# Value products of an attention stage in three single passes over high and low parts, and tail preparations spread over tiles

### What does this kernel compute?

```python
def _L0_xattn_ref(x, context, Wq, Wk, Wv, Wout, bout):
...
    sim = jnp.einsum('hid,hjd->hij', qh, kh) * SCALE
    mean = jnp.mean(sim, axis=-1, keepdims=True)
    sim = (sim - mean) * ATTN_MATRIX_SCALE + mean
    attn = jax.nn.softmax(sim, axis=-1)
    out = jnp.einsum('hij,hjd->hid', attn, vh)
...
x = x + _L0_xattn_ref(_layernorm(x, axis=-1), ctx_768, ...)
x = x + _L0_attn_ref(_layernorm(x, axis=-1), ...)
x = x + _L0_ffn_ref(_layernorm(x, axis=-1), ...)
```

### Which lines change?

For tiles 2, 3, 4 and 6 (counted from 0) of each chunk of seven tiles but the last, and tiles 0 to 5 of the last chunk (26 of 49 tiles, `PARTED`), the value product in float32 becomes three passes over rounded parts. ScalarE takes the exponential twice, once rounded into SBUF and once in place in the PSUM bank; VectorE subtracts the two into the low part, and the bank is free only then. Once a chunk ScalarE rounds the values and GpSimd forms their low part. The exponential of the chunk's correction moves from tile 3 to tile 1, the splits of `w1` move by a tile or so, and the preparations stand in eight steps behind eight tiles, in the new function `prepare`. The steps do what the removed block did, in nearly the same order.

```diff
--- before.py
+++ after.py
@@ -58,12 +58,16 @@
 MAX_AT = [None, [None, None, 0, 1], [1, 2, 3, 4]] + [[START[c - 1] + t for t in range(-1, 3)] for c in range(3, NCH)]
 HIGH_AT = [None, None, 0, 4] + [START[c - 3] + 4 for c in range(4, NCH)]
 LOW_AT = [None] * 3 + [START[c - 2] + 2 for c in range(3, NCH)]
-ALPHA_AT = [None, START[1] + 2] + [START[c] + 3 for c in range(2, NCH)]
+ALPHA_AT = [None, START[1] + 2] + [START[c] + 1 for c in range(2, NCH)]
 ADD_AT = [START[1] + 2] + [START[c + 1] + 3 for c in range(1, NCH - 1)]
 SCALE_AT = [None, START[1] + 3] + [START[c] + 5 for c in range(2, NCH)]
+PREPARE_AT = [START[c] + 5 for c in range(2, 7)] + [START[7] + t for t in (2, 4, 5)]
 RW1 = 3
-SPLIT_AT = [13, 17, 20, 24, 27, 31, 34, 38, 41]
-MIDDLE_AT = [n + (3 if i % 2 else 2) for i, n in enumerate(SPLIT_AT)]
+SPLIT_AT = [14, 15, 21, 22, 28, 29, 35, 36, 42]
+MIDDLE_AT = [15, 19, 22, 26, 29, 33, 36, 40, 43]
+PARTED = [START[c] + t for c in range(2, NCH) for t in (range(6) if c == NCH - 1 else (2, 3, 4, 6))]
+WHOLE = [n for n in range(NT) if n not in PARTED]
+VALUES_AT = [START[c] - 1 for c in range(2, NCH)]
 WARM = 10
 
 
@@ -120,6 +124,10 @@
         m_diff = sb("m_diff", [CD + 1, Q])
         alpha = sb("alpha", [CD + 1, Q])
         p32 = [sb(f"p32_{i}", [128, Q]) for i in range(RP)]
+        p_hi = [sb(f"p_hi_{i}", [128, Q], F32R) for i in range(RP)]
+        p_lo = [sb(f"p_lo_{i}", [128, Q], F32R) for i in range(RP)]
+        val_hi = [sb(f"val_hi_{p}", [128, TPC, CD + 1], F32R) for p in range(2)]
+        val_lo = [sb(f"val_lo_{p}", [128, TPC, CD + 1], F32R) for p in range(2)]
         acc = sb("acc", [CD + 1, Q])
 
 
...
@@ -315,6 +327,9 @@
         def max_ps(c):
             return PS[0:CD + 1, 1, :] if c == 0 else PM[0:CD + 1, 0, 0, :]
 
+        def parted_tiles(c):
+            return slice(0, 6) if c == NCH - 1 else slice(2, TPC)
+
         def running(c):
 
             return m_pair[(c + 1) % 2][:, 1, :]
@@ -450,7 +465,17 @@
                 pool.tensor_tensor(w1_part[2][:, e, :], w1_rest[e % 2][:, :], w1_part[1][:, e, :],
                                    ALU.subtract).then_inc(s_wr[1], 1)
 
+            def low_values(c):
+                pool.wait_ge(s_vh, c - 1)
+                if c >= 4:
+                    pool.wait_ge(s_pv, START[c - 1])
+                part = parted_tiles(c)
+                pool.tensor_tensor(val_lo[c % 2][:, part, :], val32[c % RV][:, part, :],
+                                   val_hi[c % 2][:, part, :].bitcast(F32), ALU.subtract).then_inc(s_vl, 1)
+
             for n in range(NT):
+                if n in VALUES_AT:
+                    low_values(VALUES_AT.index(n) + 2)
                 if n in MIDDLE_AT:
                     low_w1(MIDDLE_AT.index(n))
                 if n in LOW_AT:
@@ -514,6 +539,13 @@
                                scale=-1.0).then_inc(s_row, 1)
                 act.activation(m_row[c % 2][:, :], max_ps(c), ACT.Copy).then_inc(s_mb, 1)
 
+            def high_values(c):
+                act.wait_ge(s_cv[c % RV], 16 * (c // RV + 1))
+                if c >= 4:
+                    act.wait_ge(s_pv, START[c - 1])
+                part = parted_tiles(c)
+                act.activation(val_hi[c % 2][:, part, :], val32[c % RV][:, part, :], ACT.Copy).then_inc(s_vh, 1)
+
             def high_w1(e):
                 act.wait_ge(s_w1[e % RW1], 16 * (e // RW1 + 1))
                 act.activation(w1_part[0][:, e, :], w1_in[:, e % RW1, :], ACT.Copy).then_inc(s_wh, 1)
@@ -521,9 +553,19 @@
             max_rows(0)
             for n in range(NT):
                 act.wait_ge(s_sc, n + 1)
-                if n >= RP:
-                    act.wait_ge(s_pv, n - RP + 1)
-                act.activation(p32[n % RP][:, :], PS[:, n % 2, :], ACT.Exp).then_inc(s_ex, 1)
+                if n in PARTED:
+                    i = PARTED.index(n)
+                    if i >= RP:
+                        act.wait_ge(s_pv, PARTED[i - RP] + 1)
+                    act.activation(p_hi[i % RP][:, :], PS[:, n % 2, :], ACT.Exp).then_inc(s_ph, 1)
+                    act.activation(PS[:, n % 2, :], PS[:, n % 2, :], ACT.Exp).then_inc(s_ex, 1)
+                else:
+                    i = WHOLE.index(n)
+                    if i >= RP:
+                        act.wait_ge(s_pv, WHOLE[i - RP] + 1)
+                    act.activation(p32[i % RP][:, :], PS[:, n % 2, :], ACT.Exp).then_inc(s_ex, 1)
+                if n in VALUES_AT:
+                    high_values(VALUES_AT.index(n) + 2)
                 if n == 0:
                     high_part(HIGH_AT.index(n))
                     act.activation(q_hi[1][0:CD, :], q_hi[0][0:CD, :].bitcast(F32), ACT.Copy).then_inc(s_qh, 1)
@@ -650,6 +692,39 @@
                 reduce_block(0, b)
             for b in range(2):
                 reduce_block(1, b)
+            def low_probs(i):
+                dve.wait_ge(s_ex, PARTED[i] + 1)
+                if i >= RP:
+                    dve.wait_ge(s_pv, PARTED[i - RP] + 1)
+                dve.tensor_tensor(p_lo[i % RP][:, :], PS[:, PARTED[i] % 2, :], p_hi[i % RP][:, :].bitcast(F32),
+                                  ALU.subtract).then_inc(s_pl, 1)
+
+            def prepare(step):
+
+                if step == 0:
+                    dve.wait_ge(s_bout, 16)
+                    dve.tensor_tensor(xb[:, :], x_sb[:, :], bout_b[:, :], ALU.add).then_inc(s_dz, 1)
+                if step == 1:
+                    dve.wait_ge(s_aw, 48)
+                    link(dve.tensor_tensor(wn[:, :], nw[:, 0:1], nw[:, 1:2], ALU.mult))
+                    link(dve.tensor_scalar(wmask[:, :], cst[:, C_ML:C_ML + 2], wn[:, 0:1], SD ** -0.5, ALU.mult,
+                                           ALU.mult))
+                if step == 2:
+                    dve.wait_ge(s_fb, 96)
+                    dve.tensor_scalar(bs2_s[:, :], bs2_b[:, :], SHARED, None, ALU.mult).then_inc(s_dz, 1)
+                if step == 3:
+                    dve.tensor_copy(sel_b[:, :], sel_sb[:, :]).then_inc(s_dz, 1)
+                if step == 4:
+                    link(dve.tensor_copy(b1_part[:, :, :], b1_sb[:, :, :]))
+                if step == 5:
+                    link(dve.tensor_tensor(b1_sb[:, :, :], b1_sb[:, :, :], b1_part[:, :, :], ALU.subtract))
+                if step == 6:
+                    for low in (32, 64):
+                        link(dve.tensor_copy(b1_part[low:low + 32, :, :], b1_sb[low:low + 32, :, :]))
+                if step == 7:
+                    dve.tensor_tensor(b1_part[64:96, :, :], b1_sb[64:96, :, :], b1_part[64:96, :, :],
+                                      ALU.subtract).then_inc(s_dz, 1)
+
             for n in range(NT):
                 if n in HIGH_AT and n > 0:
                     if HIGH_AT.index(n) == 3:
@@ -659,6 +734,8 @@
                     add_sums(ADD_AT.index(n))
                 if n in SCALE_AT:
                     scale_sums(SCALE_AT.index(n))
+                if n in PARTED:
+                    low_probs(PARTED.index(n))
                 for c in range(1, NCH):
                     for b in range(QB):
                         if MAX_AT[c][b] == n:
@@ -667,24 +744,8 @@
                                 running_max(c)
                 if n in MIDDLE_AT:
                     middle_w1(MIDDLE_AT.index(n))
-                if n == START[2] + 6:
...
+                if n in PREPARE_AT:
+                    prepare(PREPARE_AT.index(n))
 
             dve.wait_ge(s_am, NCH - 1)
             dve.wait_ge(s_pv, NT)
@@ -896,7 +957,9 @@
                     pe.wait_ge(s_mb, 1)
                 if n == START[1]:
                     pe.wait_ge(s_qh, QB + 1)
-                if n >= 2:
+                if n - 2 in PARTED:
+                    pe.wait_ge(s_pl, PARTED.index(n - 2) + 1)
+                elif n >= 2:
                     pe.wait_ge(s_ex, n - 1)
                 keys = slice(TILE * t, TILE * t + TILE)
                 S = PS[:, n % 2, :]
@@ -916,9 +979,20 @@
                         pe.wait_ge(s_B, c + 1)
                     if c >= 2:
                         pe.wait_ge(s_cb, c - 1)
+                place, first, last = PO[0:CD + 1, c % 2, :], t == 0, t == SIZES[c] - 1
+                if n in PARTED:
+                    i = PARTED.index(n)
+                    pe.wait_ge(s_vl, c - 1)
+                    pe.wait_ge(s_ph, i + 1)
+                    pe.matmul(place, val_lo[c % 2][:, t, :], p_hi[i % RP][:, :], start=first, stop=False)
+                    pe.matmul(place, val_hi[c % 2][:, t, :], p_hi[i % RP][:, :], start=False, stop=False)
+                    pe.wait_ge(s_pl, i + 1)
+                    pe.matmul(place, val_hi[c % 2][:, t, :], p_lo[i % RP][:, :], start=False,
+                              stop=last).then_inc(s_pv, 1)
+                    return
+                i = WHOLE.index(n)
                 pe.wait_ge(s_ex, n + 1)
-                pe.matmul(PO[0:CD + 1, c % 2, :], val32[c % RV][:, t, :], p32[n % RP][:, :], start=(t == 0),
```

(6 more changed lines are left out.)

### What did one profiled run look like?

How to read it: one execution, slowest core, us unless ns; L and a number is a source line. 1 busy time by engine, 2 the same in 40 slices (tenths; PEclk the granted TensorE clock), 3 DMA queues, 4 the chain that set the end, 5 groups by cost and what they waited for, 6 DMA issues and landing times.

```text
span 143.8 us, 2211 instructions
## 1 busy us (share of the span) xinstructions
PE 135.0 (94%) x821; PEld 91.2 (63%) x821; DVE 80.1 (56%) x154; ACT 61.5 (43%) x116; POOL 54.2 (38%) x51
## 2 busy tenths in 40 slices
PE   6889999999999499999999999999999999999992
PEld 2678976666566155666566566665554766669990
DVE  5346156657719996368756826841411667557551
ACT  3183574453473143726553673457445243103400
POOL 8345512545006049088428907564500010010410
PEclk9995599999999977999999999999999999999999
DMA  4999989994302300205203220000000000000000
GB/s 133 351 344 302 237 260 392 315 256 110 99 2 73 97 5 0 73 0 170 62 11 73 97 73 5 2 0 0 0 0 0 0 5 0 0 0 5 5 2 9
DMA packets 5578, 12.81 MB, mean 89 GB/s; under 512 B 960, under 2 KB 1888, under 8 KB 5440
## 3 DMA queue, kind: packets, MB, share of 16 engines
q1 hardware_dynamic: 5280, 12.04, 27.9%
q10 hardware_dynamic: 288, 0.64, 1.5%
HBM read 12.64 MB, written 0.03 MB: 88 GB/s over the span
## 4 chain that ended last, share of the span: by engine, by line
PE 84%; DVE 10%; DMA 3%; issue 1%; POOL 0%; ACT 0%; POOLq 0%
PE PO L920 28%; PE PM L873 8%; PE PS L904 8%; PE PS L908 8%; PE PS L905 8%; PE PM L1063 4%; PE PM L965 3%; DMA x_sb<-in_x 3%; DVE m_pair L617 2%; PE PO L926 2%; PE PM L884 2%; PE PO L1071 1%; PE PS L1071 1%; PE PM L988 1%; DVE bs_s L674 1%
## 5 line engine op out<-in xcount | busy, mean ns | idle before, releaser
L920 PE MATMUL PO<-p,val 128*97 128x512 f32 x98 | 50.9, 604 | 0.0
L526 ACT ACTIVATE p<-PS 128x512 f32<-128x512 f32 x49 | 29.2, 596 | 43.2 <-PE PS L908 43.1
L617 DVE TENSOR_REDUCE m_pair<-PM 128x1 fp32r<-128x896 f32 (+2 forms) x32 | 30.9, 973 | 28.7 <-PE PM L873 28.6
L873 PE MATMUL PM<-ctx_hi,q_hi 96*128 96x448 f32 (+2 forms) x64 | 26.5, 502 | 3.3 <-DVE m_pair L617 3.3
L904 PE MATMUL PS<-q_hi,ctx_lo 96*128 96x512 f32 x49 | 27.9, 570 | 0.0
L873 PEld LDWEIGHTS PM<-ctx_hi,q_hi 96*128 96x128 f32 x64 | 12.3, 208 | 16.2 <-issue 11.8
L920 PEld LDWEIGHTS PO<-p,val 128*97 128x97 f32 x98 | 16.4, 167 | 6.5 <-issue 1.1
L908 PE MATMUL PS<-q_hi,ctx_hi 97*128 97x512 f32 x49 | 20.1, 410 | 0.0
L905 PE MATMUL PS<-q_lo,ctx_hi 96*128 96x512 f32 x49 | 20.1, 409 | 0.0
L450 POOL TENSOR_TENSOR w_part<-w_rest,w_part 128x512 bf16<-128x512 f32 x9 | 10.4, 1161 | 22.6 <-DVE w_part L631 22.6
L419 POOL TENSOR_TENSOR ctx_lo<-ctx,ctx_hi 96x896 fp32r<-96x896 f32 (+2 forms) x8 | 14.8, 1854 | 8.9 <-DVE ctx_hi L610 5.5
(11 more groups left out here) (186 smaller groups left out, 151.2 us busy)
## 6 DMA issues: line engine op xcount, KB each, us to landing
w_in<-in_w SPq DMA_DIRECT2D x8, 256.0 KB, 3.2
w_sb<-in_w SPq DMA_DIRECT2D x1, 2048.0 KB, 7.5
val<-in_ctx_n SPq DMA_DIRECT2D x6, 339.5 KB, 3.7
ctx<-in_ctx_t SPq DMA_DIRECT2D x6, 336.0 KB, 7.4
w_sb<-in_wout SPq DMA_DIRECT2D x1, 512.0 KB, 6.2
w_sb<-in_wqk_t ACTq DMA_DIRECT2D x1, 448.0 KB, 3.6
w_sb<-in_wqk_t SPq DMA_DIRECT2D x1, 448.0 KB, 4.9
w_sb<-in_wv_t SPq DMA_DIRECT2D x1, 384.0 KB, 5.4
```

The lines of the kernel that those rows point to most:

```text
L526: act.activation(p32[n % RP][:, :], PS[:, n % 2, :], ACT.Exp).then_inc(s_ex, 1)
L617: dve.tensor_reduce(place[:, b:b + 1], PM[:, 1 - b % 2, :, 0:TILE * SIZES[c] // 2], AX.XY, ALU.max).then_inc(s_mr, 1)
L873: last = pe.matmul(PM[:, 1 - b % 2, j, 0:half], q_hi[0][0:CD, 128 * b:128 * b + 128], ctx_hi[c % RHI][0:CD, half * j:half * j + half], sta ...
L920: pe.matmul(PO[0:CD + 1, c % 2, :], val32[c % RV][:, t, :], p32[n % RP][:, :], start=(t == 0), stop=(t == SIZES[c] - 1)).then_inc(s_pv, 1)
```

### What were the times without the change?

| what | us |
|---|---|
| median of 3 runs (lowest to highest) | 145.45 (145.12 to 145.69) |
| profiled execution: its own time, and its span | 145.63, 143.8 |
| PE busy over the span | 135.0 |
| DVE busy, ACT busy, POOL busy over the span | 80.1, 61.5, 54.2 |
| DVE busy, ACT busy from 20 to 30 of the span | 5.17, 6.01 |
| DVE busy, ACT busy from 72 to 80 of the span | 5.09, 3.38 |
| PE busy from 40 to 50 of the span | 8.18 |
| the eleven preparations on DVE (L672 to L686), added up | 5.8 |
| one cast of a chunk of the context on DVE (L610), mean from 20 to 92 of the span | 1.29 |

### Faster or slower?

The edit saved 2.9% of the run time.

| | median us (lowest to highest) | runs |
|---|---|---|
| before | 145.36 (142.99 to 146.93) | 10 |
| after | 140.41 (139.00 to 141.34) | 10 |

The ratio is 0.9714, with a 95% interval of 0.9641 to 0.9787: faster by 2.9%; it is taken from the executions that did not fall into the slower of two states of the clock (means 144.26 and 140.13 us, 4.13 apart), so it is nearer to 1 than the ratio of the medians, which are over all. The profiled execution after took 140.24 us, with a span of 138.5 us.

What follows compares the result with a forecast made beforehand. The prediction took TensorE to bound the chunks. It summed 145.45 - 4.2 (block) - 4.4 (passes) + 4.0 (waits) = 140.85, rounded up for GpSimd's and ScalarE's extra work to 141.2 us, range 138.4 to 144.3.

Steps and rivals of the forecast that it cites:

- The block: Preparations behind tile 13: spreading them removes TensorE's 2.5 us wait and about 1.7 us of slower clock, 4.2 us saved.
- The passes: Value products of 26 tiles: three rounded passes take 0.69 us, not about 0.86; 0.17 less each, 4.4 us saved.
- The waits in the middle chunks: Tiles 3 and 4: VectorE's addition and cast delay the subtraction; 0.8 us lost in each of five chunks, 4.0 us.
- The chain of two exponentials and a subtraction: Bank release in a three-pass tile: about 2.2 us with hand-overs, as long as TensorE's work until it wants the bank.
- the way to a slower kernel: Middle chunks: VectorE 0.3 us later at each of 20 parted tiles, gaps halve the clock; 148.7 us, chance of slower 0.10.
- The last chunk: The chunk without maximum blocks: nothing counted back for waits for the bank.
- GpSimd's and ScalarE's extra work: Extra work on these two engines: the sum of 140.85 us rounded up to 141.2 us.

### Why the total was right, and which two terms were not

**The main cause.** The kernel became faster because VectorE's small preparations for the later stages (ten instructions; the table on the kernel before counts eleven) no longer stand in one block, for which TensorE waited and behind which its clock fell. With the spread preparations alone and every value product left in float32, the kernel took 139.78 us against 144.13 before, a ratio of 0.969; the whole change has 0.971. All the rest of the change, with the block left in place, made it slower: 146.44 us against 144.13. That rest is the three-pass products with the moved splits of `w1` and the moved exponential of the correction, which no run took apart.

**The block: right.** The prediction took 4.2 us for it: 2.5 us in which TensorE waits for VectorE, and 1.7 us of slower clock behind that. With the preparations spread and nothing else changed, the trace took 66.08 us from the scores of tile 11 to those of tile 48, the last, and 70.43 before: 4.35 us. In the trace of before, the tile after the block came 4.70 us behind its predecessor instead of 1.97, so 2.7 us late (the records show 2.47 of them as a wait), at a granted clock of 1.00. The two tiles behind it came 2.41 and 2.34 us apart instead of 1.56 and 1.57, which is 1.6 us of slower clock:

```profile
46.93 0.39 PE L908 MATMUL PS<-q_hi,ctx_hi 97*128 97x512 f32 x1
50.65 0.68 PE L873 MATMUL PM<-ctx_hi,q_hi 96*128 96x448 f32 x2 [2.47 <-DVE m_pair L617]
51.63 0.40 PE L908 MATMUL PS<-q_hi,ctx_hi 97*128 97x512 f32 x1
54.04 0.63 PE L908 MATMUL PS<-q_hi,ctx_hi 97*128 97x512 f32 x1
56.38 0.39 PE L908 MATMUL PS<-q_hi,ctx_hi 97*128 97x512 f32 x1
48.00:52.00 4.00, 1.53 (x7) 1.16 (x7) 3.87 (x7) 0.00 (x0) 0.00 (x0) 1.00 0.17 64
52.00:56.00 4.00, 4.00 (x9) 2.00 (x8) 3.96 (x6) 2.23 (x4) 3.87 (x3) 0.57 0.00 0
```

The first five rows are the kernel before on TensorE, start and duration; the last two are the busy time of its engines (PE, PEld, DVE, ACT, POOL) in two stretches, then the granted clock, 1.00 and 0.57. The pass that takes 0.39 us in the records takes 0.63 at 54.04, at the lower level of the clock (1.2 instead of 2.4 GHz), and 0.39 again at 56.38. In the changed kernel and in that with the preparations alone the granted clock was 1.00 from 20 to 106 us.

**The passes: right.** Three rounded passes for one float32 product were to save 0.17 us a tile. Where nothing else binds, a tile of the middle took 1.39 to 1.41 us instead of 1.55 to 1.57, and one with a maximum block about 1.80 instead of 1.96. That is 0.165 us a tile, or 4.3 us for the 26 tiles in three passes (4.4 forecast). The Trainium skill, "FP8 and Floating Point Precision", section "TensorE Precision Notes", says that a true float32 product is four passes through the array. The trace agrees roughly: the three rounded passes take 3 x 0.23 = 0.69 us and save 0.165, so the float32 product takes about 0.86 us, 3.7 times one rounded pass.

**The waits in the middle chunks: right mechanism, too large.** A bank of scores in a three-pass tile is free only after two exponentials and VectorE's subtraction. The prediction had VectorE late with the subtraction at tile 3 of a chunk because of the addition of the sums, and counted 0.8 us in each of five chunks, 4.0 in all. The addition did delay the subtraction: putting the subtraction first took 0.35 us off in each of the five chunks. The cast at tile 4 stands in three of the five chunks only; it cost 0.25 us more in the two where it took 1.5 us, and nothing where it took 0.6. Together 5 x 0.35 + 2 x 0.25 = 2.3 us. At tile 3 the exponentials were done, in the chunk of tile 24, at 61.81 and the subtraction began at 62.28, behind the addition. It was 0.46 to 0.48 us late in all five chunks rather than 0.8, and of that 0.35 reached TensorE. The chain of two exponentials and a subtraction itself took 2.24 us from the start of the last scores pass (2.2 forecast). It was not longer than TensorE's work meanwhile, or putting the subtraction first would not have removed these waits. For the same reason the way to a slower kernel that the prediction named, VectorE late at all 20 three-pass tiles of the middle chunks and a clock that halves, did not come: eight of the 20 held TensorE up (one of them, the last, at the start of the next chunk), and the clock stayed at 1.00.

**The last chunk: missed.** The prediction counted no waits there, since it has no maximum blocks. That step failed. From the scores of tile 42 to those of tile 48 the changed kernel took 10.69 us, that with the preparations alone 9.34, though five of its six distances hold a product that is 0.165 us shorter: waits of 1.35 + 0.83 = 2.2 us. With the last chunk back in float32 the kernel took 139.08 us, and from tile 11 on its trace was 1.0 us shorter. A maximum block gives TensorE work while ScalarE and VectorE empty the bank (1.80 us from one tile's scores to the next, instead of 1.40), so a chunk without them has the least room, and this one has six three-pass tiles in a row and three of the eight steps of preparations. The short distance alone did not make a wait, however; each wait has an instruction in front of the exponentials or of the subtraction. The largest wait, in the changed kernel (start, duration):

```profile
98.14 0.59 ACT L561 ACTIVATE PS<-PS 128x512 f32<-128x512 f32 x1
98.37 1.22 DVE L720 TENSOR_TENSOR b_sb<-b_sb,b_part 96x640 f32<-96x640 f32 x1
99.63 0.69 DVE L686 TENSOR_TENSOR acc<-acc,PO 97x512 f32<-97x512 f32 x1
100.23 1.28 DVE L699 TENSOR_TENSOR p_lo<-PS,p_hi 128x512 fp32r<-128x512 f32 x2
100.97 0.50 PE L967 MATMUL PS<-q_hi,ctx_lo 96*128 96x512 f32 x1 [0.80 <-DVE p_lo L699]
```

The exponentials of tile 45 are done at 98.73. A preparation of 1.22 us and the addition come first, the subtraction starts at 100.23, and the distance of the scores is 2.47 us instead of 1.39. With the preparations back in one block behind tile 13 and all else as in the changed kernel, this distance was 1.41 us. So the largest wait, 1.1 us, comes from a preparation that was put in the same tile as a subtraction on which TensorE waits. The other waits stood in that kernel too, so the preparations do not make them. Their causes were read from the trace alone, and no run took these apart: 0.53 us at tile 46, where ScalarE waits 0.3 us for GpSimd's difference of the maxima and then forms the correction before the exponentials of tile 44; 0.32 at tile 43, where it first copies the rows of the maximum; 0.24 at tiles 44 and 45. The 0.32 us stayed with the last chunk in float32: tile 43 waits for the bank of tile 41, a three-pass tile of the chunk before.

**The sum.** The forecast for the products was -4.4 + 4.0 = -0.4 us, and in the traces it was -4.3 + 2.3 + 2.2 = +0.2. The waits that were too large in the middle and those missing at the end nearly cancel, by luck, so the total of 141.2 lay 0.8 us from the measured 140.41. The 0.35 us that the prediction added for GpSimd's and ScalarE's extra work had no row behind it; in the trace ScalarE was the late engine in 1.1 us of the last chunk's waits, and nothing was measured for GpSimd. The change as a whole would have been as fast without its larger half. Of the medians' 4.95 us the traces explain 4.1, by their lengths from the scores of tile 11 to the end, 106.26 and 102.15 us; what is left is within the scatter of the kernel before, whose runs spread over 3.9 us, with the clock of the first 20 us (0.66 granted from 10 to 20 us in one run, 0.83 in another) as the visible part.

### What carries over to other kernels?

A pass saved on the busy engine pays only as long as the engines that free its next bank stay ahead; work out the chain from the end of one use of the bank to the next for the stretch with the least other work, and with every small instruction that stands in front of the chain there, not for the average stretch. On an engine that obeys program order, put the instruction that frees a shared bank ahead of everything that merely falls in the same step: that alone took 2.9 us off the changed kernel's trace. Split a change of two halves into its halves before crediting it: here the traces give the spread preparations 4.4 us by themselves and the three-pass products nothing on top of them (0.3 us lost), and 1.2 us lost where the block stayed.

### What did the runs show of the hardware?

VectorE's small instructions do not have a fixed price next to GpSimd. The same cast of 96x896 took 0.61 us in a kernel in which VectorE did the subtraction ahead of all else at its tile, and 1.52 us in the changed kernel. In the first it began at 61.56, when a GpSimd subtraction had ended at 61.49. In the second it began at 62.89 while the same subtraction ran from 61.81 to 63.92, and ended at 64.41, 0.49 us behind it, so it seems to have waited and then run. The multiplication of 128x2 numbers took 0.23 us with the preparations alone and 1.16 us in the changed kernel (start, duration, DVE and then POOL):

```profile
53.16 1.16 DVE L710 TENSOR_SCALAR wmask<-cst,wn 128x2 f32<-128x2 f32 x1
53.14 1.16 POOL L465 TENSOR_TENSOR w_part<-w_rest,w_part 128x512 bf16<-128x512 f32 x1 [2.10 <-DVE w_part L673]
```

Both end at 54.3. The Trainium skill, "SBUF — State Buffer", section "Who interferes with whom", says that VectorE in one of its two-port modes contends with GpSimd for one pair of ports, that the engine which issues first has it for the whole instruction, and that the other is blocked fully; it counts `tensor_scalar` among the instructions that can enter such a mode. The trace agrees, with 1.16 us, up to the end of GpSimd's instruction, for one that takes 0.23 alone. The subtractions from PSUM (L699), which read one operand from SBUF, kept their 0.68 to 0.69 us in all 26 tiles of the changed kernel.

The profile's busy share hid the waits: TensorE is shown 9.85 to 10.00 of 10 us busy in stretches in which every middle chunk lost 0.35 to 0.6 us. Matmuls have modelled ends in the records, and these cover the gaps. The weight loads' waits and the distance of equal instructions showed them.
